# Layer 2's gated layer: tokens sent to their two experts in blocks of 128 slots, in place of every expert over all tokens

### What is the reference?

```python
def _L2_ffn_ref(x, w12, w3, shared_w1, shared_w2, shared_w3, router_w, expert_bias):
    xf = x.reshape(-1, d)
    shared = silu(xf @ shared_w1.T) * (xf @ shared_w2.T) @ shared_w3.T
    scores = sigmoid(xf @ router_w.T)
    _, top_idx = top_k(scores + expert_bias, 2)
    mask = one_hot(top_idx, 8).sum(axis=-2)
    gates = scores * mask
    h12 = einsum('td,ehd->teh', xf, w12)
    h1, h2 = split(h12, 2, axis=-1)
    h = silu(h1) * h2 * gates[:, :, None]
    routed = einsum('teh,edh->td', h, w3)
    return (shared + routed).reshape(b, s, d)
x = x + _L2_ffn_ref(layernorm(x), ...)
```

### Which lines change?

The call of `gated_layer_phase` for layer 2 is replaced by three phases, and the router by one that also gives every (token, expert) pair a slot.

1. `l2_shared_phase` with N = 6: the shared part in slices of 128 hidden values (`FS`), six of its eight. A slice is half a unit of before: PE takes per slice two halves of 12 matmuls of 512 columns, and 24 of 256 columns for the outputs. Weights are loaded into one raw buffer and split into two. In the same phase the router chooses, and `take_ranks` and `place_rows` count the tokens of each expert. Each expert's tokens get whole blocks of 128 slots, 23 blocks in all (`NB2`), a fixed number. POOL sends the rows of xn, with the slot's target and weight in two more columns, to `g.slots` in DRAM by indirect DMAs, 128 rows each: 8 for the first experts, 8 for the second. And in slices 2 to 5 the weights of all 8 experts (24 pieces of 256 KB, six a slice) are loaded through a ring of three buffers, split and kept in SBUF.
2. `l2_routed_phase`: for each block SP loads 128 slots, PE turns them (two transposes), reads the block's expert number from SBUF into a register (`value_load`), multiplies by that expert's weights (6 matmuls of 512 columns), turns the hidden values, and multiplies by the down weights (6 of 256 columns). ACT and DVE make the high and low parts, silu, the product and the weighted result in between; POOL scatters each result by an indirect DMA of 128 rows to `g.routed` in DRAM. On PE the order of a step is: turn block s, front of block s - 1, turn the hidden values of s - 2, down of s - 3.
3. `l2_shared_phase` with N = 2: the last two slices. It loads the two routed parts of every token (1 MB each) from `g.routed` and adds both to x, and takes the statistics for the next norm.

`clear_slots` writes zeros over `g.slots` (23 x 128 rows of 258 values, 3.0 MB) and runs inside `l2_project_phase`. The rest of the kernel is as it was.

```diff
+NB2 = T * TOP2 // P + E2 - 1
+RW2 = D + 2
+FS = 128
+NS2 = FS2 // FS
+LATE2 = 2
+PIECES = 3 * E2
+RING = 3
+BLOCKS = 3
...
+def clear_slots(nc, ctx, g):
...
+    def on_sync(sp):
+        sp.wait_ge(zeroed, 1)
+        sp.dma_start(g.slots.rearrange("(b p) c -> p b c", p=P),
+                     zeros[:, :].rearrange("p (o c) -> p o c", o=1).to_broadcast([P, NB2, RW2])).then_inc(cleared, 16)
+        sp.wait_ge(cleared, 16)
...
+        for c in range(TC):
+            own.link(dve.tensor_tensor(before16[:, c + 1, :], before16[:, c, :], mask16[:, c, :], ALU.add))
+        dve.tensor_tensor(gates[:, :, :], mask[:, :, :], scores[:, :, :], ALU.mult).then_inc(mask_done, 1)
...
+    def take_ranks(pe):
+        pe.matmul(ranks, matrices[:, 1, :], before16[:, :, :].rearrange("p c e -> p (c e)"), start=True, stop=False, skip_group_check=True)
+        pe.matmul(ranks[:, 0:TC * E2], matrices[:, 0, :], mask16[:, :, :].rearrange("p c e -> p (c e)"),
+                  start=False, stop=True, skip_group_check=True).then_inc(ranks_done, 1)
...
+    def read_ranks(dve):
+        dve.wait_ge(ranks_done, 1)
+        own.link(dve.tensor_scalar(counts[:, :], ranks[:, TC * E2:(TC + 1) * E2], 63.5, 1.0 / P, ALU.add, ALU.mult))
+        dve.tensor_copy(slot[:, :, :], ranks[:, 0:TC * E2].rearrange("p (c e) -> p c e", c=TC)).then_inc(r.ranks_read, 1)
+    def place_rows(dve):
+        wide = [P, TC, E2]
+        own.link(dve.tensor_scalar(counts[:, :], counts[:, :], ROUND, None, ALU.add))
+        own.link(dve.tensor_scalar(counts[:, :], counts[:, :], ROUND, None, ALU.subtract))
+        for e in range(E2):
+            own.link(dve.tensor_tensor(base[:, e + 1:e + 2], base[:, e:e + 1], counts[:, e:e + 1], ALU.add))
+        own.step(dve.tensor_scalar(ends[:, :], base[0:1, 1:E2 + 1], float(P), 2.0 * T, ALU.mult, ALU.add))
...
+    def second_row(dve):
+        dve.wait_ge(r.sent[0], 16 * TC)
+        set_row(dve, 1)
...
+    def send(pool, w, chunks):
+        pool.wait_ge(r.rows_set, w + 1)
+        for c in chunks:
+            pool.indirect_dma_start(g.slots[:, :], bass.IndirectOffsetOnAxis(ap=where[:, w, c:c + 1], axis=0),
+                                    rows[:, c, :], None).then_inc(r.sent[w], 16)
...
+        def pieces(n):
+            if not dispatch or n < 2:
+                return range(0)
+            share = -(-PIECES // (N - 2))
+            return range((n - 2) * share, min((n - 1) * share, PIECES))
+        with nc.Block() as block:
+            @block.sync
+            def _(sp):
+                def load(n):
+                    if n >= 1:
+                        sp.wait_ge(gu_lo_done, n)
+                    sp.dma_start(gu_raw[:, :, :, :], d["w_shared2"][first + n, :, 0:2, :, :]).then_inc(gu_loaded, 16)
+                    if n >= 1:
+                        sp.wait_ge(dn_lo_done, n)
+                    sp.dma_start(dn_raw[:, :], d["w_shared2"][first + n, :, 2, :, :].rearrange("p k f -> p (k f)")).then_inc(dn_loaded, 16)
+                def stage(i):
+                    if i >= RING:
+                        sp.wait_ge(we_lo_done, i - RING + 1)
+                    sp.dma_start(staged[i % RING][:, :, :], d["w_experts2"][i // 3, :, i % 3, :, :]).then_inc(staged_loaded[i % RING], 16)
...
+                    route.on_sync(sp)
+                load(1)
+                if dispatch:
+                    for i in range(RING):
+                        stage(i)
+                else:
+                    for w in range(2):
+                        sp.dma_start(parts[w][:, :, :], g.routed[w * T:(w + 1) * T, :].rearrange("(c p) e -> p c e", p=P)).then_inc(part_loaded[w], 16)
+                for n in range(1, N):
+                    if n + 1 < N:
+                        load(n + 1)
+                    for i in pieces(n):
+                        if i + RING < PIECES:
+                            stage(i + RING)
+                if dispatch:
+                    sp.wait_ge(route.sent[0], 16 * TC)
+                    sp.wait_ge(route.sent[1], 16 * TC)
+                    for b in range(BLOCKS):
+                        load_block(sp, g, b)
...
+                    if n == 1 and q == 1 and dispatch:
+                        pe.wait_ge(route.ranks_read, 1)
...
+                        last.then_inc(down_done, 1)
+                if dispatch:
+                    norm.on_tensor(pe)
+                for n in range(N):
+                    front(n, 0)
+                    if n >= 1:
+                        down(n - 1, 1)
+                    if n == 1 and dispatch:
+                        route.take_ranks(pe)
+                    front(n, 1)
+                    if n == 0 and dispatch:
+                        route.take_logits(pe)
...
+                for n in range(N):
+                    for q in range(2):
+                        silu_of(n, q)
+                        high(n, q)
+                    if n == 0 and dispatch:
+                        route.sigmoid(act)
+                    if 1 <= n and n + 1 < N:
+                        split_gu(n + 1)
+                    if n + 1 < N:
+                        split_dn(n + 1)
+                    for i in pieces(n):
+                        split_piece(i)
...
+                if dispatch:
+                    route.on_gpsimd(pool)
+                for n in range(1, N):
+                    low_gu(n)
+                    low_dn(n)
+                    if dispatch and n >= 2:
+                        i = n - 2
+                        route.send(pool, i // 2, range(i % 2 * TC // 2, (i % 2 + 1) * TC // 2))
...
+                else:
+                    own = Chain(dve, steps)
+                for n in range(N):
+                    for q in range(2):
+                        product(n, q)
+                        low(n, q)
+                        if dispatch and n == 1 and q == 0:
+                            route.read_ranks(dve)
+                    if dispatch and n == 0:
+                        route.choose(dve)
+                    if dispatch and n == 1:
+                        route.place_rows(dve)
+                    for i in pieces(n):
+                        low_piece(i)
+                    if dispatch and n == 3:
+                        route.second_row(dve)
...
+                def front(b):
+                    e = pe.value_load(s.expert[0:1, b:b + 1], min_val=0, max_val=E2 - 1)
+                    pe.wait_ge(x_hi_done, b + 1)
+                    pe.wait_ge(x_lo_done, b + 1)
+                    if b >= 2:
+                        pe.wait_ge(silu_done, b - 1)
+                        pe.wait_ge(hidden_done, b - 1)
+                    for k in range(KC):
+                        w = [part[:, bass.ds(e, 1), 0:2, k, :].rearrange("p o w f -> p (o w) f") for part in (s.w_hi, s.w_lo)]
+                        last = mm3(pe, gu_bank[b % 2][:, :].rearrange("p (w f) -> p w f", w=2), (x_hi[b % 2][:, k, :], x_lo[b % 2][:, k, :]), w, k == 0, k == KC - 1)
+                    last.then_inc(gu_done, 1)
+                    return e
...
+                experts = {}
+                for step in range(NB2 + 3):
+                    if step < NB2:
+                        turn_x(step)
+                    if 0 <= step - 1 < NB2:
+                        experts[step - 1] = front(step - 1)
+                    if 0 <= step - 2 < NB2:
+                        turn_h(step - 2)
+                    if 0 <= step - 3:
...
+            def _(pool):
+                for b in range(NB2):
+                    pool.wait_ge(target_set, b + 1)
+                    pool.wait_ge(result_done, b + 1)
+                    pool.indirect_dma_start(g.routed[:, :], bass.IndirectOffsetOnAxis(ap=s.target[:, b:b + 1], axis=0),
+                                            result[b % OUTS][:, :], None).then_inc(scattered[b % OUTS], 16)
...
         with ExitStack() as turned:
             allocate_turned(nc, turned, g, "n5")
-            g.cw = turned.enter_context(nc.sbuf_tensor("cw2", [P, TC, U2], F32))
-            gated_layer_phase(nc, g, d, "l2", U2, d["w_units2"], l2_router)
+            with ExitStack() as experts:
+                l2_buffers(nc, experts, g)
+                l2_shared_phase(nc, g, d, "l2", 0, NS2 - LATE2)
+                l2_routed_phase(nc, g, d)
+            l2_shared_phase(nc, g, d, "l2b", NS2 - LATE2, LATE2)
         if upto < 6:
```

More of the change, by code:

```diff
@@ L20 @@
 BF16 = mybir.dt.bfloat16
+I32 = mybir.dt.int32
 ALU = mybir.AluOpType
@@ L49 @@
 U1 = PAIRS1 + ES1 * HS1 // P
-E2, H2 = 8, 256
+E2, H2, TOP2 = 8, 256, 2
 FS2 = 1024
-U2 = E2 + FS2 // FU
 NEG = -1.0e30
@@ L1754, in place @@
             return hi[:, fc, t:t + 512], lo[:, fc, t:t + 512], g.bias_cols[:, BQ2 if which == Q else BK2, fc:fc + 1]
+        clear = clear_slots(nc, ctx, g)
         with nc.Block() as block:
+            @block.sync
+            def _(sp):
+                clear.on_sync(sp)
+            @block.gpsimd
+            def _(pool):
+                clear.on_gpsimd(pool)
             @block.tensor
```

(42 more changed lines are left out.)

377 lines of the change are left out of this document (335 added, 42 removed).

### What does the profiler show before the change?

How to read it: one execution, slowest core, us unless ns; L and a number is a source line. 1 busy time by engine, 2 the same in 40 slices (tenths; PEclk the granted TensorE clock), 3 DMA queues, 4 the chain that set the end, 5 groups by cost and what they waited for, 6 DMA issues and landing times. The chain is left out here.

```text
span 1583.6 us, 25401 instructions
## 1 busy us (share of the span) xinstructions
PE 1481.6 (94%) x8774; PEld 1192.1 (75%) x8774; DVE 919.2 (58%) x1691; ACT 704.7 (44%) x1101; POOL 284.2 (18%) x287
## 2 busy tenths in 40 slices
PE   5799999899999999999998799999899899998894
PEld 4444444588888988888887678888688788887883
DVE  7778887555555545555557534444566455556556
ACT  5266667244434334344342355555433343343432
POOL 2101100011222212212120123333200122120100
PEclk8899999699999999999998899999999799999997
DMA  6711210111111111111100124555111211101000
GB/s 231 230 31 32 61 31 3 33 55 47 40 60 40 41 58 40 59 40 40 60 26 14 53 75 135 144 139 139 37 54 54 74 40 40 60 26 41 1 0 27
DMA packets 49637, 95.44 MB, mean 60 GB/s; under 512 B 8559, under 2 KB 28533, under 8 KB 48693
## 3 DMA queue, kind: packets, MB, share of 16 engines
q1 hardware_dynamic: 49589, 94.79, 19.8%
HBM read 83.79 MB, written 10.75 MB: 60 GB/s over the span
## 5 line engine op out<-in xcount | busy, mean ns | idle before, releaser
L1238 DVE TENSOR_TENSOR hidden_l<-silu_l,up_l 128x512 f32<-128x512 f32 x176 | 121.0, 688 | 307.3 <-ACT silu_l L1178 307.3
L1178 ACT ACTIVATE silu_l<-gate_l 128x512 f32<-128x512 f32 x176 | 105.2, 598 | 426.0 <-PE up_l L75 426.0
L75 PE MATMUL out_l<-dn_hi_l,h_lo_l 128*128 128x256 f32 x704 | 199.2, 283 | 0.0
L74 PE MATMUL out_l<-dn_lo_l,h_hi_l 128*128 128x256 f32 x704 | 199.1, 283 | 0.0
L73 PE MATMUL out_l<-dn_hi_l,h_hi_l 128*128 128x256 f32 x704 | 199.0, 283 | 0.0
L798 DVE TENSOR_REDUCE maxima<-a_scores 128x1 f32<-128x512 f32 x256 | 164.4, 686 | 42.1 <-PE a_scores L736 41.3
L1210 POOL TENSOR_TENSOR gu_lo_l<-gu_raw_l,gu_hi_l 128x1024 fp32r<-128x1024 f32 x42 | 100.7, 2398 | 408.2 <-ACT gu_hi_l L1170 408.2
L1262 DVE SCALAR_TENSOR_TENSOR x_sb<-out_l,cw,x_sb 128x256 f32<-128x256 f32 x352 | 150.0, 477 | 30.6 <-PE out_l L75 25.0
L765 ACT ACTIVATE probs<-b_scores 128x1024 f32<-128x1024 f32 x128 | 131.0, 1023 | 67.0 <-PE b_scores L695 64.9
L73 PE MATMUL gate_l<-xnT_hi_n,gu_hi_l 128*128 128x512 f32 x352 | 139.9, 398 | 2.6 <-DVE xnT_lo_n L191 2.6
L1244 DVE TENSOR_TENSOR h_lo_l<-hidden_l,h_hi_l 128x512 fp32r<-128x512 f32 x176 | 139.3, 791 | 4.4
(11 more groups left out here) (369 smaller groups left out, 3030.2 us busy)
## 6 DMA issues: line engine op xcount, KB each, us to landing
gu_raw_l<-w_units SPq DMA_DIRECT2D x44, 512.0 KB, 3.7
spread_l<-cw_rows SPq DMA_DIRECT2D x64, 256.0 KB, 3.7
dn_raw_l<-w_units SPq DMA_DIRECT2D x44, 256.0 KB, 2.6
k_stack<-k_stacks SPq DMA_DIRECT2D x8, 768.0 KB, 5.7
up_raw_l<-w SPq DMA_DIRECT2D x40, 128.5 KB, 3.3
dn_raw_l<-w SPq DMA_DIRECT2D x40, 128.0 KB, 2.1
phi_a<-fside SPq DMA_DIRECT2D x8, 512.0 KB, 3.3
k_stacks<-kq_parts SPq DMA_DIRECT2D x8, 384.0 KB, 2.6
```

What stands on the lines that cost most here:

```text
L74: pe.matmul(out, lhs[0], rhs[1], start=False, stop=False, skip_group_check=True)
L75: return pe.matmul(out, lhs[1], rhs[0], start=False, stop=stop, skip_group_check=True)
L1178: act.activation(silu[:, q % 2, :], gate[:, q % 2, :], ACT.Silu).then_inc(silu_done, 1)
L1238: dve.tensor_tensor(hidden[:, q % 2, :], silu[:, q % 2, :], up[:, q % 2, :], ALU.mult).then_inc(hidden_done, 1)
```

### What were the times without the change?

| | us |
|---|---|
| median of 3 runs | 1587.24 |
| lowest, highest | 1586.04, 1593.71 |
| the profiled execution | 1585.52 |
| its span in the trace | 1583.6 |
| PE busy in it | 1481.6 |
| DVE, ACT, POOL busy | 919.2, 704.7, 284.2 |

### What happened to the run time?

Change in run time: -1.1%.

The changed kernel takes 1569.1 us (median of 4 runs, 1567.9 to 1572.6) beside 1586.6 for the kernel before in the same series (4 runs, 1584.7 to 1593.7). The ratio is 0.9885, 95% interval 0.9856 to 0.9914: 17.5 us faster. The forecast was 1574 us, faster. The profiled execution took 1568.1 us, its span 1566.3, where before it was 1583.6.

The account below looks back on a forecast made before the run. PE was taken to bound layer 2's gated stage. Parts A, B and C, 91.4 + 85.7 + 33.2, gave 210.3 us for 223.2, 12.9 less, so 1574 us; range 1552 to 1604.

Parts of the forecast that it names:

- part A: First new phase, six shared slices with router, dispatch and expert weight loading: 91.4 us for 56.5 us of matmuls.
- part B: Routed phase, 23 blocks of 128 slots: 69.6 us, plus 16.1 for reading expert numbers, 85.7 in all.
- part C: Last new phase, two shared slices, then adding the routed parts and the sums: 33.2 us.
- The read of the expert's number: PE's `value_load` once a block in part B, without a measured price: 0.7 us a block, 16.1 us.
- rival 1: Part B blocks PE-bound with the expert-number load hidden: stage 194.2 us, time 1558; chance 0.22.
- Rival 2: Exposed loads in PE's queue bound part B, slower above 1.26 us a block; at 1.7, 1597; chance 0.24.
- The ring: Three buffers for expert pieces, slices 2 to 5: reloads 2.6 us, ring chain 11.6 beside compute 11.2; 12.0 a slice taken.
- The clock: Sign for part A: PE's clock stays high through 2 to 3 us gaps; half clock costs up to 4 us a slice.
- The row sends: 16 indirect sends on POOL in part A: 1.3 us each, hidden, since up to 2.4 each costs nothing.
- Rival 3: POOL bounds at 3.3 us an indirect send: stage 224.6 us, time 1589; chance 0.12.
- `place_rows`: Part A, ahead of slice 2's first product: 34 chained small DVE operations at 0.22, 7.5 us.
- The clearing: Zeroing 3.0 MB of slots during the 35.5 us projection: 31 or 21 us by transfer size, hidden.

Follow-up runs that it names:

- `in_place`: Changed kernel with expert weights loaded straight into the low weights' tile and split there, no ring: 1557.0 us, timed again 1559.8 us, ratio 0.9823 to the kernel before.
- `after_again`: The changed kernel itself, unaltered, timed again on another chip: 1569.1 us, ratio 0.9876 to the kernel before.
- `sends_behind_alone`: Changed kernel, ring kept, with only the row sends moved behind later low parts on POOL: 1570.9 us, ratio 0.9876 to the kernel before.
- `in_place_early_late`: Changed kernel with in-place loads, early split, two raw weight buffers and block numbering behind slice 5: 1557.4 us beside 1589.0 for the kernel before.
- the early split: Changed kernel, ring kept, with ACT splitting the next slice's weights between a slice's two halves: 1571.3 us beside 1581.5 for the kernel before.
- the late numbers: Changed kernel, ring kept, with nine small DVE operations that number the blocks moved behind slice 5: 1572.5 us beside 1589.0 for the kernel before.
- the moved sends: Row sends moved behind later low parts on POOL; on top of `in_place_early_late`: 1550.9 us, ratio 0.9776 to the kernel before.

### Why was the prediction right, and where it was wrong?

The forecast, 1574, is 5 us above the median, and faster was right. That it came so close is luck: the reads were put 16.1 us too high, and part A 9.6 and the code behind the stage 3.7 us too low. By its own steps:

| step | predicted | measured |
|---|---|---|
| to the first matmul | 7.5 | 7.6 |
| from there to slice 2 | 30.3 | 32.5 |
| slice 2 | 11.7 | 12.6 |
| slices 3 and 4 | 12.0 each | 14.3, 13.7 |
| slice 5 to the end of A | 17.9 | 20.3 |
| part A | 91.4 | 101.0 |
| part B without the reads | 69.6 | 70.2 |
| the 23 reads | 16.1 | 0 |
| part C | 33.2 | 31.7 |
| stage | 210.3 | 202.9 |
| behind the stage | 127.0 | 130.7 |

- **The read of the expert's number** was the term with no row, and its size failed. The read takes 0.56 to 0.64 us, near the 0.7 assumed, but it lies beside the queued matmuls and not between them. The end of the range that had it at nothing was right: rival 1's mechanism is what happened. Its time, 1558, did not come, since part A cost 9.6 us more. Rival 2 needed 1.26 us a block that the matmuls do not cover; a block takes 2.55 us with the read and without it, so that part is nothing.
- **The ring** was seen, but under-priced. I took a reload as 2.6 us, from transfers in a stage where the DMA engines were 11% busy. In slices 3 and 4 they are 60% busy, and the median piece lands in 3.3; that the one comes of the other was not tried. And I took the larger of two chains, 11.6 and 11.2, where they chain on each other: ACT's in-order queue puts the slice's silu behind the pieces, so a late piece delays the compute chain, whose end then delays the next weights. `in_place` shows the compute chain by itself: 11.2 in slices 3 and 4 at full clock, where the changed kernel takes 14 to 15.
- **The clock.** I wrote that it stays high through gaps of 2 to 3 us and that half clock would cost up to 4 us a slice. The record shows 0.87 to 0.88 in slices 2 to 4, with half clock behind the gaps. In slice 4's front the first twelve matmuls take 4.35 us (1299.65 to 1304.00), in slice 3's 2.87 (1285.34 to 1288.21): 1.5 us, and some 0.8 in slice 3's down half. But the sign did not mean what I had said. In `after_again` the same slices 2 and 4 had the clock at 1.00 and took 12.3 and 14.0 us, beside 12.6 and 13.7 here: with the ring, half clock did not make them longer. Nor do the pauses alone decide the level. In the first `in_place` run half clock came some 1.0 us behind a pause of 1.82 us, and in the second full clock stayed behind pauses of 2.06, 1.43 and 2.56 us. What decides it stays open.
- **The row sends** were right for this kernel: 0.96 us busy and 1.27 apart, against 1.3 taken and 2.4 allowed. `sends_behind_alone` shows them hidden. Rival 3 is out. My test looked at POOL's busy time alone, though. In `in_place_early_late` the sends cost some 5 us by their place in the queue, at the same busy time.
- **`place_rows`** was 8.4 us for 7.5; one of its operations took 1.11 us for 0.17 while a POOL pass ran (1271.43 to 1272.69).
- **The clearing** is hidden, and lands 13.0 us after its issue, well under the 21 to 31 estimated. The projection is no longer than it was: the next load is issued at 1168.55, before at 1169.04.
- **Behind the stage** I had forecast no change, and it was 3.7 us more. The difference is the clock at its start (0.60 for 0.75) and in a stretch of attention some 100 us behind the stage. I had put this term at no change because the code is the same; the time of the same code was not. Why the clock is lower there was not tried.

### What carries over to other kernels?

When a change swaps full-width work on the bound engine for many small stages, the saving is what remains after the restarts; look at which in-order queue holds the next stage's first input, and not only at how busy that engine is. Loads staged through a small ring make an engine wait in its queue, with the critical work behind it; splitting in place, in the tile that holds the result, needs no ring. And remove such holds in order: the early split, the late numbers and the moved sends were each worth nothing while the ring was there, and together, with a second raw buffer, once it had gone, a further 9 us (1559.8 to 1550.9; the stage 194.5 to 185.5). And before a small difference between two kernels is given to the changed stage, look at the equal code around it: here it alone moved by up to 4 us.
